# A recurrent recommender kernel: ScalarE copies the candidate's input products of a pair of steps to SBUF, with their bias

**Profiler page.** The page is one execution under the profiler, slowest core; times in us unless marked ns, Lnnn a source line. Parts: engine busy times, 40 slices in busy tenths (PEclk is TensorE's granted clock), DMA queues, the critical chain, the costliest instruction groups (busy, mean ns, idle before and its releaser), DMA issues.

```text
span 1084.8 us, 24292 instructions
## 1 busy us (share of the span) xinstructions
PE 968.0 (89%) x6041; PEld 825.7 (76%) x6041; DVE 752.3 (69%) x2915; ACT 536.1 (49%) x1687; POOL 549.8 (51%) x684
## 2 busy tenths in 40 slices
PE   4699999999999999989999998999798877878776
PEld 2698888888888888878888877887687655656554
DVE  7557676676766766768888876887655566666665
ACT  7345555555555555555555544554444334444442
POOL 5777777777767777666777474774610000000000
PEclk9579999999999999999999998999987899999998
DMA  4111111111111111111111111212341110010010
GB/s 128 18 23 27 31 26 26 31 27 26 31 29 27 27 28 29 26 24 35 31 32 30 30 29 35 38 32 41 28 25 25 24 39 19 19 39 19 19 39 0
DMA packets 103326, 32.84 MB, mean 30 GB/s; under 512 B 92979, under 2 KB 102644, under 8 KB 103284
## 3 DMA queue, kind: packets, MB, share of 16 engines
q1 hardware_dynamic: 86004, 23.49, 10.4%
q0 software_dynamic: 17280, 8.88, 6.6%
HBM read 21.10 MB, written 0.73 MB: 20 GB/s over the span
## 4 chain that ended last, share of the span: by engine, by line
PE 62%; DVE 17%; issue 7%; ACT 6%; POOL 3%; DMA 2%; DVEq 1%; POOLq 0%; SPq 0%; ACTq 0%
PE bank_r L644 22%; PE bank_n L644 6%; PE bank_z L644 5%; PE bank L664 5%; PE bank_r L638 5%; DVE m_t L1164 5%; ACT r_t L944 4%; PE bank L657 4%; PE bank L658 4%; PE bank_z L638 4%; DVE keep_t L1181 3%; PE bank_n L638 3%; DVE az_t L1177 3%; DVE bank_n L1170 3%; POOL fetched L491 3%
## 5 line engine op out<-in xcount | busy, mean ns | idle before, releaser
L491 POOL DMA_INDIRECT fetched<-emb,stage_idx x520 | 496.4, 955 | 154.2 <-issue 139.2
L944 ACT ACTIVATE r_t<-bank_r,bias_col 128x64 f32<-128x64 f32 (+1 forms) x432 | 144.7, 339 | 345.6 <-PE bank_r L644 345.4
L1164 DVE SCALAR_TENSOR_TENSOR m_t<-bank_n,bias_col,r_t 128x64 f32<-128x64 f32 (+1 forms) x432 | 134.3, 314 | 222.1 <-ACT r_t L944 185.2
L644 PE MATMUL bank_r<-keep_t,minus_r 128*128 128x64 f32 (+1 forms) x864 | 184.3, 300 | 78.7 <-DVE keep_t L1181 76.6
L644 PEld LDWEIGHTS bank_r<-keep_t,minus_r 128*128 128x128 f32 x864 | 135.2, 197 | 149.8 <-DVE keep_t L1181 141.9
L644 PE MATMUL bank_n<-state,gw 128*128 128x64 f32 (+1 forms) x864 | 187.9, 304 | 0.0
L949 ACT ACTIVATE z_t<-bank_z,bias_col 128x64 f32<-128x64 f32 (+1 forms) x432 | 144.8, 339 | 75.1 <-PE bank_z L644 65.0
L644 PE MATMUL bank_r<-v_t,gw 128*128 128x64 f32 (+1 forms) x864 | 178.5, 293 | 1.4 <-DVE v_t L1194 0.2
L644 PE MATMUL bank_z<-state,gw 128*128 128x64 f32 (+1 forms) x864 | 169.7, 282 | 0.0
L1170 DVE SCALAR_TENSOR_TENSOR bank_n<-m_t,bias_col,bank_n 128x64 f32<-128x64 f32 (+1 forms) x432 | 136.7, 320 | 14.9
L957 ACT ACTIVATE n_t<-bank_n 128x128 f32<-128x128 f32 (+1 forms) x416 | 104.8, 252 | 84.4 <-DVE bank_n L1170 81.0
(11 more groups left out here) (156 smaller groups left out, 1085.9 us busy)
## 6 DMA issues: line engine op xcount, KB each, us to landing
ring<-state SPq DMA_DIRECT2D x160, 64.0 KB
mult<-att_dram SPq DMA_DIRECT2D x72, 128.0 KB, 3.1
fetched<-emb,stage_idx POOLq DMA_INDIRECT x520, 2.3
gw<-gate_w SPq DMA_DIRECT2D x1, 768.0 KB, 5.2
aw<-att_w SPq DMA_DIRECT2D x2, 256.0 KB, 3.6
att_dram<-ring SPq DMA_DIRECT2D x4, 128.0 KB
ring<-ints SPq DMA_DIRECT2D x1, 411.0 KB, 3.7
gw<-gate_w SPq DMA_DIRECT2D x2, 192.0 KB, 5.3
```

Of the source, the lines that this page charges most:

```text
L491: return nc.gpsimd.indirect_dma_start(out=dst, out_offset=None, in_=emb[:, :], in_offset=bass.IndirectOffsetOnAxis(ap=idx, axis=0))
L644: last = mm(to[:, lo:lo + width], w_of(mode), h[:, at:at + width], start=False, stop=True, skip_group_check=True)
L944: last = A(r_t[:, at:at + width], bank_r[:, lo + at:lo + at + width], ACT.Sigmoid, bias=bias(mode, R_))
L1164: last = v.scalar_tensor_tensor(m_t[:, at:at + width], bank_n[q][:, hn + at:hn + at + width], bias(mode, HN_), r_t[:, at:at + width], ALU. ...
```

**Starting point.**

- time, median of 3 runs: 1081.17 us (1079.91 to 1084.33)
- profiled execution: 1086.5 us, span 1084.8 us
- busy: PE, PE weight loads: 968.0 us (89%), 825.7 us (76%)
- busy: DVE, ACT, POOL: 752.3 us (69%), 536.1 us (49%), 549.8 us (51%)
- chain that ended last: PE 62%, DVE 17%, issue 7%, ACT 6%

**Task.**

```python
gi = x @ wih.T + bih                    # of every time step
def step(h, inp):
    g, v = inp
    gh = h @ whh.T + bhh
    i_r, i_z, i_n = jnp.split(g, 3, axis=-1)
    h_r, h_z, h_n = jnp.split(gh, 3, axis=-1)
    r = jax.nn.sigmoid(i_r + h_r)
    z = jax.nn.sigmoid(i_z + h_z)       # AUGRU: av * sigmoid(...)
    n = jnp.tanh(i_n + r * h_n)         # n: the candidate
    h_new = (1.0 - z) * n + z * h       # AUGRU: (1 - z) * h + z * n
```

**Modification.** The candidate's input products go to a PSUM bank of their own, `bank_x`. After the tanh of every odd step ScalarE copies a pair of steps' input products from there to an SBUF tile `xn_t`, adding the bias. The sum ahead of tanh is then one `tensor_tensor` of two SBUF tiles with a PSUM output, for all columns at once, also where two modes share a tile. The state's candidate products open their own PSUM accumulation in `bank_n`, whose second 128 columns take the sum.

```diff
+        xn_t = sb("xn_t", [P, 2 * P])
-        bank_n = [bank(f"bank_n{q}") for q in range(2)]
+        bank_x = bank("bank_x")
+        bank_n = bank("bank_n")
...
 # TensorE
-                    add_state(bank_n[q], 4 * S, phase, u, lambda mode: gw[:, 6 * mode + 3 + N_, :],
-                              h).then_inc(n_mm, 1)
+                    add_state(bank_n, 0, phase, lambda mode: gw[:, 6 * mode + 3 + N_, :], h,
+                              begins=True).then_inc(n_mm, 1)
...
                         pe.wait_ge(r_ok, t1)
                         seed(bank_r, into, R_, x_of)
-                        seed(bank_n[1 - q], into, N_, x_of)
+                        pe.wait_ge(x_ok, body * 4 + (u // 2 + 1))
+                        seed(bank_x, into, N_, x_of).then_inc(x_mm, 1)
...
 # ScalarE
+            def copy_x(into, pair):
+                act.wait_ge(x_mm, pair)
+                for mode, at, width in into.parts:
+                    src, to = bank_x[:, 0:2 * into.width], xn_t[:, 0:2 * into.width]
+                    if width < into.width:
+                        src = src.rearrange("p (t c) -> p t c", t=2)[:, :, at:at + width]
+                        to = to.rearrange("p (t c) -> p t c", t=2)[:, :, at:at + width]
+                    last = A(to, src, ACT.Identity, bias=bias(mode, N_))
+                last.then_inc(x_ok, 1)
...
-                    A(n_t[:, 0:w], bank_n[q][:, lo:lo + w], ACT.Tanh).then_inc(n_ok, 1)
+                    A(n_t[:, 0:w], bank_n[:, P:P + w], ACT.Tanh).then_inc(n_ok, 1)
+                    if u % 2:
+                        copy_x(nxt or phase if u == UN - 1 else phase, body * 4 + (u // 2 + 2))
...
 # VectorE
-                        last = v.scalar_tensor_tensor(m_t[:, at:at + width], bank_n[q][:, hn + at:hn + at + width],
+                        last = v.scalar_tensor_tensor(m_t[:, at:at + width], bank_n[:, at:at + width],
                                                       bias(mode, HN_), r_t[:, at:at + width], ALU.add, ALU.mult)
                     last.then_inc(mul_ok, 1)
                     dve.wait_ge(mul_ok, t1)
-                    for mode, at, width in phase.parts:
-                        to = bank_n[q][:, lo + at:lo + at + width]
-                        last = v.scalar_tensor_tensor(to, m_t[:, at:at + width], bias(mode, N_), to, ALU.add, ALU.add)
-                    last.then_inc(pre_ok, 1)
+                    if u % 2 == 0:
+                        dve.wait_ge(x_ok, body * 4 + (u // 2 + 1))
+                    v.tensor_tensor(bank_n[:, P:P + w], m_t[:, 0:w], xn_t[:, lo:lo + w], ALU.add).then_inc(pre_ok, 1)
```

More of the change, by code:

```diff
@@ L199, in build_dien @@
         bank_2 = bank("bank_2")
-        sort_bank = [bank_z[0], bank_z[1], bank_n[0], bank_n[1]]
+        sort_bank = [bank_z[0], bank_z[1], bank_x, bank_n]
         att_dram = nc.dram_tensor("att_dram", [NG, ROWS, S], F32, kind="Internal").ap()
@@ L270, in build_dien @@
         n_mm = sem("n_mm")
+        x_mm = sem("x_mm")
+        x_ok = sem("x_ok")
         r_ok = sem("r_ok")
@@ L637, in seed, with add_state @@
                         x = x.rearrange("p (t c) -> p t c", t=2)[:, :, at:at + width]
-                    mm(out_, gw[:, 6 * mode + g, :], x, start=n == 0, stop=True, skip_group_check=True)
-            def add_state(to, off, phase, u, w_of, h):
-                for mode, at, width in phase.parts:
-                    lo = off + u % 2 * phase.width + at
-                    last = mm(to[:, lo:lo + width], w_of(mode), h[:, at:at + width], start=False, stop=True,
-                              skip_group_check=True)
+                    last = mm(out_, gw[:, 6 * mode + g, :], x, start=n == 0, stop=True, skip_group_check=True)
+                return last
+            def add_state(to, lo, phase, w_of, h, begins=False):
+                for n, (mode, at, width) in enumerate(phase.parts):
+                    last = mm(to[:, lo + at:lo + at + width], w_of(mode), h[:, at:at + width],
+                              start=begins and n == 0, stop=True, skip_group_check=True)
                 return last
@@ L692, in _ @@
             pe.wait_ge(s_filed["x1"], 2)
-            for to, g in ((bank_r, R_), (bank_z[0], Z_), (bank_n[0], N_)):
-                seed(to, ALONE, g, lambda width: ticks(0, 0, 2, width))
+            for to, g in ((bank_r, R_), (bank_z[0], Z_), (bank_x, N_)):
+                last = seed(to, ALONE, g, lambda width: ticks(0, 0, 2, width))
+            last.then_inc(x_mm, 1)
             def target_queries():
@@ L742, in one @@
                             pe.wait_ge(s_ptc, 3)
+                    lo = u % 2 * phase.width
                     pe.wait_ge(keep_ok, t1)
-                    add_state(bank_r, 0, phase, u, lambda mode: minus_r[:, mode, :], keep_t)
+                    add_state(bank_r, lo, phase, lambda mode: minus_r[:, mode, :], keep_t)
                     pe.wait_ge(v_ok, t1)
-                    add_state(bank_r, 0, phase, u, lambda mode: gw[:, 6 * mode + 3 + R_, :],
+                    add_state(bank_r, lo, phase, lambda mode: gw[:, 6 * mode + 3 + R_, :],
                               v_t).then_inc(r_mm, 1)
@@ L749, in one @@
                     h = state[:, (u + UN - 1) % UN, :]
-                    add_state(bank_n[q], 4 * S, phase, u, lambda mode: gw[:, 6 * mode + 3 + N_, :],
-                              h).then_inc(n_mm, 1)
-                    add_state(bank_z[q], 0, phase, u, lambda mode: gw[:, 6 * mode + 3 + Z_, :], h).then_inc(z_mm, 1)
+                    add_state(bank_n, 0, phase, lambda mode: gw[:, 6 * mode + 3 + N_, :], h,
+                              begins=True).then_inc(n_mm, 1)
+                    add_state(bank_z[q], lo, phase, lambda mode: gw[:, 6 * mode + 3 + Z_, :], h).then_inc(z_mm, 1)
                     m = body * 4 + (u // 2 + 1)
@@ L875, in _ @@
                 file_pair(0, 0, 0, q).then_inc(s_filed["x1"], 1)
+            def copy_x(into, pair):
[7 more added lines that the diff above has]
+                last.then_inc(x_ok, 1)
+            copy_x(ALONE, 1)
             def target_copies():
@@ L1158, in one @@
                     q, t1 = u // 2 % 2, base + (u + 1)
-                    lo, hn = u % 2 * w, 4 * S + u % 2 * w
+                    lo = u % 2 * w
                     before, after = state[:, (u + UN - 1) % UN, 0:w], state[:, u, 0:w]
```

**Outcome.** Change in run time: +1.4%.

The changed kernel takes 1097.04 us (median of 4 runs, 1095.24 to 1098.93), the kernel before 1080.91 us beside it: a ratio of 1.0143, 95% interval 1.0114 to 1.0172. It is slower by 1.4%, 16 us, where 18 us less had been forecast.

A forecast was written before the change was run, and what follows sets the result against it. The prediction took each of 416 steps as one chain through TensorE, ScalarE and VectorE, where the change acts. Gains of 13 us and 4.6 us, about 17.8 us together, took 1081.2 to 1063.4; it predicted 1063 us, 1052 to 1075.

The forecast's parts named there:

- on work long done: Added semaphore waits of the change: said to be on work already finished; no time was added for them.
- The size of the shorter sum: Second VectorE sum, ahead of tanh: 356 ns wide and 289 narrow become 286 and 226, estimated 0.065 us less per step.
- the 203 steps: Steps of 416 where TensorE's weight load waited for keep_t, taken as those that gain: 203 x 0.065 = 13 us.
- the gain whole for the even steps: Narrow stretch: the even step's tanh had idled 0.19 us for this sum, so its shortening counts in full.
- The two-mode steps: In 16 steps with two modes, two narrow 289 ns sums become one wide of about 286 ns: 4.6 us gained.
- The way in which it was to become slower: ScalarE's copies and filing copies delay the next sigmoid 0.15 us in 208 odd steps, 31 us: about 1095 us; slower 0.05.
- 0.3 and 0.4 us had been assumed: ScalarE's added copy per pair of steps, 208 in all: 0.3 us narrow, 0.4 wide, expected to fit before the next sigmoid.

**Why the prediction failed.**

The forecast was 1063 us (1052 to 1075), faster; measured were 1097.04 us, 1.4% slower than before. About 10 of the 16 us are the change's at an equal granted clock; the other 6 go with a lower clock in its runs (at the end of this section).

**The main cause: a wait that was already satisfied, priced at nothing.** The prediction said that the added semaphore waits are "on work long done", and left them out of the sum. This is the step that failed. The work was indeed long done: in every even step the copy had ended at least 0.87 us before the sum began. But the wait for it stands in VectorE's program between m_t (the sum of h_n and its bias, times r) and the sum ahead of tanh, with a register instruction that works out its value, and that instruction itself carries the wait for m_t. So it runs after m_t, and the sum only after it: the distance from m_t's start to the sum's start grew from 0.39 to 0.47 us wide (128 columns) and from 0.32 to 0.41 us narrow (64 columns). Put alone into the kernel before, with nothing else of the change, such a wait cost 18.4 us (1079.7 to 1098.1 us, at nearly the same clock), which is 208 even steps x 0.09 us. With the wait moved to where VectorE stood idle, ahead of the wait for r_t, the changed kernel fell from 1097.0 to 1084.2 us, by about 7 us at equal clock. The Trainium skill, Perfetto Trace Analysis, in its section on the per-instruction lifecycle, tells the two kinds apart: an instruction that the sequencer handles alone holds the sequencer while it waits for its semaphore, whereas a VectorE operation is pushed into a wait queue and the sequencer goes on to the next. The trace agrees in that the register instruction that waits for m_t starts 0.39 us behind m_t's start and the sum only 0.08 us behind that; that section gives no price.

The trace of the kernel before had this price in it. VectorE's v_t follows tanh; in steps 0 and 4 of a body it also waits for a semaphore of the DMA queue, against a value worked out in a register. Tanh and v_t in the narrow stretch before, first in a step 4 (with the new state behind them), then in a step 7:

```profile
239.90 0.22 ACT L957 ACTIVATE n_t<-bank_n 128x64 f32<-128x64 f32 x1 [0.19 <-DVE bank_n L1170]
...
240.23 0.23 DVE L1191 TENSOR_TENSOR v_t<-z_t,n_t 128x64 f32<-128x64 f32 x1 [0.23 <-ACT n_t L957]
...
240.49 0.23 DVE L1198 TENSOR_TENSOR state<-v_t,keep_t 128x64 f32<-128x64 f32 x1
...
245.97 0.22 ACT L957 ACTIVATE n_t<-bank_n 128x64 f32<-128x64 f32 x1
...
246.22 0.23 DVE L1191 TENSOR_TENSOR v_t<-z_t,n_t 128x64 f32<-128x64 f32 x1 [0.17 <-ACT n_t L957]
```

v_t starts 0.33 us behind tanh with the second wait and 0.25 us without it. A difference of 0.08 us between two steps that do the same work was the number the sum lacked.

The same lines show that a second wait need not cost anything. The new state waits for v_t and for keep_t, and it starts 0.03 us behind v_t's end, just as the sum with its one wait starts 0.03 us behind m_t's end in the kernel before. There the trace has the wait for keep_t, long done, on the separate instruction, and the wait that ends last, for v_t, on the operation itself. In every case that cost time it is the other way round: the wait that ends last (for m_t, for r_t, for tanh) stands on the separate instruction and the satisfied one on the operation. m_t shows both: in the kernel before it has a second wait, for its product, on a separate instruction and carries the wait for r_t itself; with the copy's wait moved ahead of it, the separate instruction carries the wait for r_t, and m_t starts 0.05 us later behind r_t. No run changed this alone, so it is a reading of the trace, not an experiment.

**The size of the shorter sum was nearly right.** 0.065 us per step had been estimated; 0.055 us wide (356 to 301 ns) and 0.053 us narrow (289 to 236 ns) were measured, 22.5 us over 216 wide and 200 narrow sums, if every step could use them.

**The steps that gain were counted by the wrong wait.** The prediction took the 203 steps in which TensorE waits for keep_t as those in which the sum is last, 13 us. But keep_t comes from az_t in AUGRU steps, and az_t waits for the sigmoid z_t, and behind that for an instruction that works out its address. In the kernel before az_t started 0.53 us behind z_t's start; with the sum shorter, in odd steps, 0.51 us. Those two chains had been within 0.02 us of each other, and shortening one of them by 0.055 us moved the step of the stretch with AUGRUs alone from 2.47 to 2.46 us. With the wait moved and the address instruction taken away too (az_t multiplied by a constant tile, the attention's weights left out) the odd step fell to 2.41 us, and the kernel by 6.7 us against the one with the wait moved alone. In the narrow stretch, which has no az_t, steps 3 and 5 of a body did gain (2.00 to 1.94 us), while step 1 (2.15 us in both) and step 7, at the loop's turn (2.16 to 2.19 us), did not, and step 4 became longer (2.07 to 2.14 us, and 2.16 us with the wait moved). With the wait moved, a whole narrow body takes 16.44 us where it took 16.46 us: in the stretch in which the prediction called the gain whole for the even steps, nothing of it is left. TensorE is busy 15.98 of the 16.40 us of such a body in the kernel before, so it may be what sets the body's length; no run tested that.

**The two-mode steps gave nothing of their 4.6 us.** One sum took the place of two there, but az_t waits for z_t. From tanh to tanh the eight middle ones of these 16 steps took about 3.4 us each, before and after. In such a step of the kernel after, z_t's two halves end at 809.14 and VectorE idles until az_t:

```profile
808.62 0.52 ACT L970 ACTIVATE z_t<-bank_z,bias_col 128x64 f32<-128x64 f32 x2 [0.37 <-PE bank_z L648]
808.88 0.30 DVE L1193 TENSOR_TENSOR bank_n<-m_t,xn_t 128x128 f32<-128x128 f32 x1
...
809.40 0.29 DVE L1199 TENSOR_TENSOR az_t<-z_t,mult 128x128 f32<-128x128 f32 x1 [0.22 <-ACT z_t L970]
```

The sum ended at 809.18, and az_t started only at 809.40, recorded as released by z_t.

**The way in which it was to become slower was another one.** The prediction named the copies, delaying the next sigmoid by 0.15 us, with 1095 us. That this lies close to what was measured is luck, for the mechanism is another: with the wait moved, copies of one column instead of all took 1083.1 us instead of 1084.2 us. Without moving the wait they took 1089.6 us instead of 1097.0 us, but at a higher clock; at equal clock about 2 us are left, not more than the estimate's error. The copies were also priced a little low: 0.37 us narrow and 0.47 us wide, where 0.3 and 0.4 us had been assumed.

**What stays open.** The mean clock granted to TensorE was 0.950 to 0.955 of full speed in the four runs of the changed kernel and 0.956 to 0.973 in 33 runs of the kernel before, and all the kernels' times fall by about 0.6 us for each 0.001 of it. The one profiled execution of the kernel before that met 0.954 took 1086.5 us, and its span is 9.1 us shorter than that of the changed kernel at 0.952. Compared at equal clock, by straight lines with one slope through the runs of all the kernels, the change costs about 10 us, an estimate good to 1 to 2 us, and about 6 of the 16 us go with the clock. A single stretch shows what the clock costs: 3.4 us at the lower level, 1.2 GHz, behind 7 us in which TensorE was busy 6.66 us, made a narrow body take 17.8 us instead of 16.5 us. Whether the change brings the lower clock about, or its runs only met it, no run shows.

Of the 10 us, the repeated steps account for 0.1 to 0.2 us in each of some 50 bodies, 5 to 8 us. The wait alone costs 19 us at equal clock, so the rest of the change gives some 9 us back; which steps give them was not separated. With the wait moved the kernel is still about 3 us above the one before. About 1.4 us of these lie in the 11 bodies with AUGRUs alone (20.18 us where it was 20.05 us); the rest was not settled. That the state's candidate products now have one PSUM bank instead of two was not tested by itself.

**What to carry to other kernels.**

In a chain of short operations (0.2 to 0.4 us) a second wait can cost time even if it is always satisfied: here 0.05 to 0.09 us each time, where the wait that ended last stood on an instruction of its own ahead of the operation. Price every added wait like an instruction, above all one whose value a register instruction has to work out, and look in the trace's records which instruction carries which wait. Before a shortened operation is counted as gain, find the next operation of the same engine and what else releases it; here the second chain was 0.02 us behind. A count of waits on the last link of a chain does not tell which of its inputs was last. And compare a difference of about 1% at the same granted clock: here more than a third of it went with the clock.

**What the runs showed of the hardware.**

An extra satisfied wait on VectorE cost 0.09 us where a register instruction carried the wait that ended last, 0.07 us where a semaphore instruction carried it, and still 0.05 to 0.07 us ahead of an operation for which the engine stood idle anyway. Where the operation itself carried the wait that ended last, a second wait on an instruction ahead of it cost nothing that shows: the new state starts 0.03 us behind v_t's end, as an operation with one wait does.

A bias column costs ScalarE about 0.09 us per instruction. In the kernel after, by shape, the sigmoid with a bias, the tanh without one, the copy with one and the attention's relu without:

```profile
L965 ACT ACTIVATE r_t<-bank_r,bias_col 128x128 f32<-128x128 f32 x200 | 73.4, 367 | 136.5 <-PE bank_r L648 135.1
...
L978 ACT ACTIVATE n_t<-bank_n 128x128 f32<-128x128 f32 x216 | 59.9, 277 | 62.2 <-DVE bank_n L1193 60.4 <-issue 1.0
...
L893 ACT ACTIVATE xn_t<-bank_x,bias_col 128x128 f32<-128x128 f32 x116 | 41.7, 366 | 6.4 <-PE bank_x L642 6.0
...
L936 ACT ACTIVATE att<-bank 128x128 f32<-128x128 f32 x108 | 29.0, 269 | 0.0
```

At 128 columns it is 366 and 367 ns with a bias and 269 and 277 ns without, for these four functions. So the copy of two narrow steps, 128 columns, took 0.37 us where 0.3 us had been assumed by a sigmoid of 64 columns. The Trainium skill, ScalarE: Activation LUTs, states in its section on what a table load costs that each operand with one value per partition adds about 93 ns to an activation; the trace agrees, with 90 ns between sigmoid and tanh.
